# Reordered opening, split gate products and one-pass ternary signs in a pre-norm retention and ternary FFN kernel

**Trace summary.** The page is one execution under the profiler, slowest core; times in us unless marked ns, Lnnn a source line. Parts: engine busy times, 40 slices in busy tenths (PEclk is TensorE's granted clock), DMA queues, the critical chain, the costliest instruction groups (busy, mean ns, idle before and its releaser), DMA issues.

```text
span 210.9 us, 3633 instructions; the slowest of 8 cores (203.0 to 210.9 us)
## 1 busy us (share of the span) xinstructions
PE 195.7 (93%) x1301; PEld 132.5 (63%) x1301; DVE 160.3 (76%) x376; ACT 145.9 (69%) x228; POOL 168.1 (80%) x203
## 2 busy tenths in 40 slices
PE   7595999999999999999999999999999999699980
PEld 2243965577745768667765787567766775457670
DVE  0847765999799999799398665936399769767994
ACT  2245749998589856999396462956699988677920
POOL 3616393999896499998999999899979897976871
PEclk9999769999999999999999999999999999979997
DMA  4689910030000300000000000020000000200103
GB/s 141 126 231 331 299 48 0 2 100 4 0 3 0 99 0 3 2 0 0 3 0 0 3 0 0 20 83 0 3 3 2 0 3 0 99 0 3 50 27 122
DMA packets 7569, 9.54 MB, mean 45 GB/s; under 512 B 512, under 2 KB 6912, under 8 KB 7552
## 3 DMA queue, kind: packets, MB, share of 16 engines
q1 hardware_dynamic: 7408, 9.31, 14.7%
q10 hardware_dynamic: 144, 0.02, 0.1%
HBM read 7.22 MB, written 2.10 MB: 44 GB/s over the span
## 4 chain that ended last, share of the span: by engine, by line
PE 44%; DVE 12%; POOL 9%; issue 2%; ACT 1%; DVEq 0%; POOLq 0%
PE ring L1209 19%; PE acc L1209 17%; PE front L1191 2%; PE front L1209 2%; PE front L1306 2%; POOL x L382 2%; DVE g2T_lo L1024 2%; POOL h_res L468 2%; DVE bn L914 1%; DVE y L999 1%; DVE work L1010 1%; POOL h_res L466 1%; DVE ret L947 1%; POOL xhat L382 1%; POOL rstd L374 1%
## 5 line engine op out<-in xcount | busy, mean ns | idle before, releaser
L679 ACT ACTIVATE ring<-ring,b_full,w_scale 128x512 f32<-128x512 f32 x32 | 23.9, 748 | 19.8 <-PE ring L1209 19.8
L454 POOL TENSOR_TENSOR work<-work,square 128x512 f32<-128x512 f32 x26 | 33.0, 1270 | 4.0 <-ACT square L668 1.1
L1209 PE MATMUL acc<-w_hi,g1T_hi 128*128 128x256 f16 x128 | 34.9, 273 | 0.0
L1209 PE MATMUL acc<-w_hi,g1T_lo 128*128 128x256 f16 x128 | 34.9, 273 | 0.0
L1209 PE MATMUL acc<-w_lo,g1T_hi 128*128 128x256 f16 x128 | 34.9, 273 | 0.0
L1105 DVE SCALAR_TENSOR_TENSOR g1T_lo<-ring,part_inv,g1T_hi 128x512 f16<-128x512 f32 x32 | 23.4, 737 | 9.6 <-ACT g1T_hi L683 9.6
L1024 DVE SCALAR_TENSOR_TENSOR g2T_lo<-ring,gate_col,g2T_hi 128x512 f16<-128x512 f32 x32 | 23.8, 745 | 5.4 <-ACT square L668 2.8
L646 ACT ACTIVATE ring<-ring 128x512 f32<-128x512 f32 x32 | 19.0, 595 | 7.7 <-PE ring L1209 7.7
L1209 PE MATMUL ring<-xhT_hi,w_lo 128*128 128x512 f16 x64 | 24.2, 379 | 0.0
L1209 PE MATMUL ring<-xhT_hi,w_hi 128*128 128x512 f16 x64 | 24.2, 379 | 0.0
L713 ACT ACTIVATE g2T_hi<-ring,gate_col 128x512 f16<-128x512 f32 x32 | 22.0, 687 | 1.1
(11 more groups left out here) (232 smaller groups left out, 488.8 us busy)
## 6 DMA issues: line engine op xcount, KB each, us to landing
x_in<-x_dram SPq DMA_DIRECT2D x3, 512.0 KB, 5.4
out_dram<-y SPq DMA_DIRECT2D x6, 256.0 KB, 2.3
w_raw<-L_attn_W_dram SPq DMA_DIRECT2D x2, 512.0 KB, 8.2
x<-L_attn_W_dram SPq DMA_DIRECT2D x1, 1024.0 KB, 13.7
wfc_raw<-L_ffn_W_fc_dram SPq DMA_DIRECT2D x1, 1024.0 KB, 11.9
wproj_raw<-L_ffn_W_proj_dram SPq DMA_DIRECT2D x2, 512.0 KB, 10.8
rows<-rows_dram SPq DMA_DIRECT2D x1, 640.0 KB, 8.8
x_in<-x_dram SPq DMA_DIRECT2D x2, 256.0 KB, 4.0
```

The costliest lines, as they stand in the source:

```text
L454: pool.tensor_tensor(total, total, square[:, square_home(b, c)], ALU.add).then_inc(sq_added, 1)
L679: act.activation(g[:], g[:], ACT.Gelu_apprx_tanh, bias=b1_full[:, c:c + 1], scale=w1_scale[:, 0:1]).then_inc(gelu1, 1)
L1209: mm = pe.matmul(dst, lhsT, rhs, start=first and n == 0, stop=last and n == len(parts) - 1, **kw)
```

**Starting point.**

| | before |
|---|---|
| time, median of 3 runs | 209.62 us (209.53 to 234.34) |
| profiled execution, its slowest core (core 2) | span 210.9 us |
| cores of that execution | 203.0 to 210.9 us |
| PE / POOL / DVE / ACT busy, core 2 | 93% / 80% / 76% / 69% |
| core 2, granted TensorE clock at 15 to 20, 20 to 25, 25 to 30, 30 to 35 us | 1.00, 0.66, 0.71, 0.95 |
| core 5, the same stretches | 1.00, 1.00, 1.00, 1.00 |
| core 2, DMA share at 15 to 20 and 20 to 25 us | 0.98, 0.97 |

**Computes.**

```python
# x: (16, 1024, 256); core c takes x[2c:2c+2], 2048 tokens
x = x + attn(layernorm(x))       # no weight or bias
x = x + ffn(layernorm(x))

def attn(x):                     # H = 256, F = 1024
    sig = sigmoid(x @ W_ret + b_ret)
    ret = scan over the sequence: r_t = 0.5*sig_t + 0.5*r_(t-1), r_(-1) = 0
    h = layernorm(x + ret) * s1 + bias1
    f = gelu_tanh(h @ W1 + b1) @ W2 + b2
    return layernorm(h + f) * s2 + bias2

def absmean(W):                  # ternary weight
    g = mean(abs(W)) + 1e-6
    return sign(W/g) * minimum(round(abs(W/g)), 1)

def ffn(x):
    h = gelu_erf(x @ absmean(W_fc).T)
    h = layernorm(h) * ln_w + ln_b
    return h @ absmean(W_proj).T
```

**Change tried.**

- SyncE issues the load of x's block 1 ahead of both halves of W1, where it stood between them.
- ScalarE does the gates' tanh of block 0 between the two square sums of W1, where it stood behind both. W_proj's absolute sums move from the opening to chunks 2 and 3 of block 0. The sign pass loses its Relu (Sign of w + thr, and VectorE takes min(w > thr, sign)); all four halves are done in block 1, where two had been in block 0, and so are the four passes of VectorE, of which one had been in block 0.
- TensorE computes W1's totals directly (with s1 squared as weights), and takes the gates by the high parts first. The order of its opening is new, with other keep_warm counts.
- VectorE prepares block 0's inverse roots (variance plus epsilon, negated mean) in GpSimd's stead, and finds W1's root behind hs.

```diff
-WARM_START, WARM_X0, WARM_PARTS, WARM_RET, WARM_SUMS, WARM_XHAT = 15, 4, 5, 2, 3, 0
+WARM_START, WARM_X0, WARM_PARTS, WARM_GATES = 15, 4, 3, 4
 NORM_SCALE = 2.0 ** 10
...
-WARM_SCAN, WARM_BACK = 3, 3
-ABS_TOTALS_AT = 1
+WARM_SCAN = 1
+ABS_SUMS_AT, ABS_TOTALS_AT = (2, 3), 7
...
-BELOW_AT = {(0, 3): (0, 0), (0, 7): (0, 1), (1, 1): (1, 0), (1, 4): (1, 1)}
+SIGNS_AT = {(1, 0): (0, 0), (1, 1): (0, 1), (1, 4): (1, 0), (1, 5): (1, 1)}
...
             sp.wait_ge(x_first[1], 16)
+            load(1)
             weight(w1_raw[:, 0:1], W1[0:P, :], "W1_0")
-            load(1)
             weight(w1_raw[:, 1:2], W1[P:2 * P, :], "W1_1")
...
+                if from_vector(n, b):
+                    pool.wait_ge(eps_added[n], 1)
+                    pool.tensor_tensor(rstd[n][:], var_eps[n][:], expo[:], ALU.pow).then_inc(rs_done[n], 1)
+                    pool.wait_ge(negated[n], 1)
+                    pool.wait_ge(rs_done[n], 1)
...
-            def below(n, half):
+            def signs(n, half):
 
                 if (n, half) == (0, 0):
-                    act.wait_ge(nthr_ready, 1)
+                    act.wait_ge(abs_read, 1)
                 raw = (wfc_raw, wproj_raw)[n]
                 chunks = raw.shape[1] // 2
                 flat = raw[:, half * chunks:(half + 1) * chunks].rearrange("p c d -> p (c d)")
                 dst = scratch[n][:, half * F:(half + 1) * F]
-                act.activation(dst, flat, ACT.Sign, bias=nthr[:, n:n + 1], scale=-1.0).then_inc(signs_done, 1)
-                act.wait_ge(signs_done, 2 * n + half + 1)
-                act.activation(dst, dst, ACT.Relu).then_inc(below_done[n], 1)
+                act.activation(dst, flat, ACT.Sign, bias=thr[:, n:n + 1]).then_inc(signs_done[n], 1)
+
+            def w1_squares(kc):
+                act.wait_ge(loaded[f"W1_{kc}"], 16)
+                act.activation(w1_junk[:, kc], w1_raw[:, kc], ACT.Square, accum_out=w1_sq[:, kc:kc + 1])\
+                    .then_inc(sums_w1, 1)
 
             def w2_high(half):
                 cut = slice(half * FC // 2, (half + 1) * FC // 2)
@@ -693,8 +706,10 @@
                         high_parts(k + 1, x0T_hi, x0_transposed, x0_hi)
...
-                    if (k, c) in BELOW_AT:
-                        below(*BELOW_AT[k, c])
+                    if k == 0 and c in ABS_SUMS_AT:
+                        abs_sums_proj(ABS_SUMS_AT.index(c))
...
-            high_parts(0, x0T_hi, x0_transposed, x0_hi)
-            for kc in range(KC):
-                act.wait_ge(loaded[f"W1_{kc}"], 16)
-                act.activation(w1_junk[:, kc], w1_raw[:, kc], ACT.Square, accum_out=w1_sq[:, kc:kc + 1])\
-                    .then_inc(sums_w1, 1)
+            high_parts(0, x0T_hi, x0_transposed, x0_hi, ring_banks(0))
+            w1_squares(0)
             act.wait_ge(ret_scaled, 2)
             gates_tanh(0)
+            w1_squares(1)
             act.wait_ge(loaded["W2"], 16)
             act.activation(w2_junk, w2_raw.rearrange("p c n -> p (c n)"), ACT.Square,
                            accum_out=sq_sum[:, S_W2:S_W2 + 1]).then_inc(sums_w2, 1)
             high_parts(1, x0T_hi, x0_transposed, x0_hi, ring_banks(0))
-            act.wait_ge(w1_scaled, 2)
+            act.wait_ge(w1_scaled, 1)
             for kc in range(KC):
                 act.activation(w1_hi[:, kc], w1_raw[:, kc], ACT.Copy, scale=w1_inv[:, kc:kc + 1])\
                     .then_inc(w1_hi_done, 1)
+            high_parts(0, xhT_hi, xh_transposed, xh_hi, ring_banks(2))
             abs_sums_fc()
-            high_parts(0, xhT_hi, xh_transposed, xh_hi, ring_banks(2))
-            for half in range(2):
-                abs_sums_proj(half)
             act.wait_ge(w2_scaled, 1)
             w2_high(0)
 
@@ -782,9 +793,10 @@
                 for n, name in enumerate(("b1", "bias1", "ln_w", "ln_b")):
                     go(dve.tensor_reduce(out=small[:, n:n + 1], in_=column(name), axis=AX_X, op=ALU.max,
                                          apply_absolute_value=True))
-                go(dve.tensor_tensor(s1_sq[:], column("s1"), column("s1"), ALU.mult))
...
                 power_roots(slice(S_W1, S_W1 + 1), ring[2][:, 0:1])
 
             def w1_scales():
-                powers(slice(S_W1, S_W1 + 1), w1_scaled, 1)
-                dve.tensor_scalar(w1_inv[:], column("s1"), part_inv[:, S_W1:S_W1 + 1], None, ALU.mult)\
+                n = slice(S_W1, S_W1 + 1)
+                dve.tensor_scalar(w1_inv[:], column("s1"), ipow2[:, n], PART_SCALE * 2.0 ** -64, ALU.mult, ALU.mult)\
                     .then_inc(w1_scaled, 1)
-                link(dve.tensor_scalar(w1_scale[:], pow2[:, S_W1:S_W1 + 1], 1.0 / (NORM_SCALE * PART_SCALE), None,
-                                       ALU.mult))
+                go(dve.tensor_scalar(w1_scale[:], root[:, n], 2.0 ** 64 / (NORM_SCALE * PART_SCALE), None, ALU.mult))
+
...
-                dve.wait_ge(below_done[n], half + 1)
+                dve.wait_ge(signs_done[n], half + 1)
                 dve.scalar_tensor_tensor(flat_dst, flat, thr[:, n:n + 1], scratch[n][:, half * F:(half + 1) * F],
-                                         ALU.is_gt, ALU.subtract).then_inc(ternary_done, 1)
+                                         ALU.is_gt, ALU.min).then_inc(ternary_done, 1)
...
-            setup_parts = {(0, 0): [lambda: w2_low(1)], (0, 4): [lambda: ternary(0, 0)], (1, 0): [lambda: ternary(0, 1)],
-                           (1, 4): [lambda: ternary(1, 0)], (1, 6): [lambda: ternary(1, 1)]}
+            setup_parts = {(0, 0): [lambda: w2_low(1)], (0, 7): [thresholds], (1, 1): [lambda: ternary(0, 0)],
+                           (1, 2): [lambda: ternary(0, 1)], (1, 5): [lambda: ternary(1, 0)],
+                           (1, 6): [lambda: ternary(1, 1)]}
...
+            def root_inputs(n):
+
+                dve.wait_ge(st_ready[n], 1)
+                dve.tensor_scalar(var_eps[n][:], mv[n][:, :, 1], *VARIANCE[n], ALU.mult, ALU.add)\
+                    .then_inc(eps_added[n], 1)
+                dve.tensor_scalar(neg_mean[n][:], mv[n][:, :, 0], -1.0, None, ALU.mult).then_inc(negated[n], 1)
 
...
             aggregate_x(0)
+            root_inputs("x")
             small_columns()
+            normalise(0, x0, x_in[:, 0], "x", x0_first, X0_BY_VECTOR)
             retention_root()
-            normalise(0, x0, x_in[:, 0], "x", x0_first, X0_BY_VECTOR)
             retention_scale()
             retention_low()
-            low_parts(0, x0T_hi, x0T_lo, x0_hi, x0_lo)
+            low_parts(0, x0T_hi, x0T_lo, x0_hi, x0_lo, ring_banks(0))
             moments_x(1)
             aggregate_x(1)
-            w1_squares()
             scan(0)
-            w1_root()
-            residual_in(0, w1_scales)
+            residual_in(0, w1_root_and_scales)
+            root_inputs("h")
             hidden_sums()
             low_parts(1, x0T_hi, x0T_lo, x0_hi, x0_lo, ring_banks(0))
             normalise(0, xhat, hs, "h", xhat_first, XHAT_BY_VECTOR)
             w1_low()
             low_parts(0, xhT_hi, xhT_lo, xh_hi, xh_lo, ring_banks(2))
             hidden_scales()
-            thresholds()
             w2_low(0)
...
+            def w1_totals():
+
+                pe.wait_ge(columns_squared, 2)
+                pe.matmul(ring[2][:, COLUMNS_AT:COLUMNS_AT + 2], ones[:], sq_sum[:, S_B1:S_BIAS1 + 1],
+                          start=True, stop=True)
+                for kc in range(KC):
+                    pe.wait_ge(sums_w1, kc + 1)
+                    pe.matmul(ring[2][:, 0:1], s1_sq[:, kc:kc + 1].to_broadcast([P, P]), w1_sq[:, kc:kc + 1],
+                              start=kc == 0, stop=kc == KC - 1)
+                pe.matmul(ring[2][:, W1_RAW_AT:COLUMNS_AT], ones[:], w1_sq[:], start=True, stop=True)\
+                    .then_inc(totals_w1, 1)
+
+            def first_bias_products():
+
+                for kc in range(KC):
+                    pe.wait_ge(loaded[f"W1_{kc}"], 16)
+                pe.wait_ge(loaded["cols"], 16)
+                bias_products(0, BIAS_FIRST)
+
...
+            def gates_by_high(b, m):
+
+                cols_m = slice(m * P, (m + 1) * P)
+                if (b, m) == (0, 0):
+                    pe.wait_ge(wret_hi_done, 1)
+                for kc in range(KC):
+                    if m == 0:
+                        pe.wait_ge(x0_hi, nth(b, KC, kc + 1))
+                    products(front[m][:], ((wret_hi[:, kc, cols_m], x0T_hi[:, kc]),), first=kc == 0, last=False)
+                if (b, m) == (0, 0):
+                    pe.wait_ge(wret_lo_done, 1)
+                for kc in range(KC):
+                    products(front[m][:], ((wret_lo[:, kc, cols_m], x0T_hi[:, kc]),), first=False, last=False)
+
+            def gates_by_low(b, m):
+
+                for kc in range(KC):
+                    if m == 0:
+                        pe.wait_ge(x0_lo, nth(b, KC, kc + 1))
+                    mm = products(front[m][:], ((wret_hi[:, kc, m * P:(m + 1) * P], x0T_lo[:, kc]),),
```

(101 more changed lines are left out.)

**Predicted.** The opening was taken as bound by waits for DMA and each engine's queue order. About 4 us gained on a slow core, less 1.2 for the ternary pass, gave about 3 off the slowest: 206.4 us, range 203.6 to 209.4.

**After the run.** Run time went up by 2.7%.

The changed kernel takes 214.75 us (median of 5 runs, 213.73 to 214.85) against 210.04 us before: ratio 1.0272, 95% interval 1.0213 to 1.0331. By the medians it is slower by 4.7 us. The ratios and intervals here are of fast runs alone, since now and then an execution takes 25 to 28 us longer (234.34 us once among the five of the kernel before), while medians and ranges are of all runs.

A forecast was written before the change was run, and what follows sets the result against it.

The forecast's parts named there:

- tanh and hs earlier: Opening, slow core: with tanh ahead of W1's second square sum, the scan starts about 1.5 us sooner.
- with the clock less often down, some 2 more: Opening, slow core: transposes of xhat some 2 us sooner, with high products done ahead and the clock less often down.
- The prediction's own way to the other side: Opening: x ahead of W1 delays tanh, TensorE idles, clock drops, plus the added ternary pass: 211 us; no own chance given.
- the ternary work: Block 1: one more VectorE pass of 1.28 us ahead of the statistics GpSimd waits for, charged 1.2 us.
- W1's totals about 0.5 us sooner: Opening, slow core: W1's totals no longer wait for VectorE, a gain of about 0.5 us.
- about 1: Opening on a core like core 5, which did not wait: about 1 us earlier.
- 0 for ScalarE: Dropped Relus and moved absolute sums relieve ScalarE, which ends no long wait there: 0 us.
- it carries through: After b_full GpSimd works without a pause to xhat of block 1, so an earlier b_full moves block 1 by as much.

**Why the prediction was wrong.**

The prediction was 206.4 us, faster by 3; measured were 214.75 us, slower by 4.7. It rested on three steps: the opening ends 4 us earlier on a slow core, that carries through to the end, and the moved ternary work costs 1.2 us. Below, the end of the opening is the instruction b_full on VectorE, hs is the sum of x and the scan's result in block 0, and xhat of block 2 is its normalisation on GpSimd.

**The main cause.** The change's ternary schedule costs 3.0 us on every core, and its opening leaves TensorE at half its clock on the slow cores, which eats what the earlier tanh gained. Shown: with the ternary part alone put on the kernel before, the time went to 213.55 us (ratio 1.0182, 1.0101 to 1.0263) and the stretch from the end of the opening to xhat of block 2 from 49.5 to 52.5 us on all cores. With 24 matmuls on a constant added to the changed kernel's opening, the clock stayed at 1.00 and the time fell from 214.75 to 210.9 us (ratio to the kernel before 1.0272 and 1.0076). With both undone the kernel took 208.47 us (ratio 0.9961, 0.9922 to 0.9999).

**Right: tanh and hs earlier.** Ahead of W1's second square sum, tanh let hs start about 2 us earlier in the median (17.9 for 19.9 us) and 3.8 us earlier on the latest core (19.4 for 23.2 us), more than the 1.5 us forecast.

**Wrong: "with the clock less often down, some 2 more".** This is the step that turned the sign of the opening: 4 us earlier were forecast for its end on the slowest core, and it came at 35.3 us in both kernels. The clock was down on more of the way. The slowest core's TensorE idled 2.22 us before the first transposes back, and then had one-column bias products, small transposes and W1's totals; it was granted 0.50 from 20 to 30 us, where the slow core of before had 0.66 and 0.71. From hs to the end of the opening a core at full clock took 11.8 us and the slowest 15.9. The change had taken the number of matmuls on a constant from 37 to 27, and the prediction put no price on that. The Trainium skill, TensorE: Matmul & The Clock Gate, Part 1: The HAM clock gate, says that "the default state is throttled, and activity releases the throttle"; the run with the added matmuls agrees, 1.00 for 0.50 around the same work. Which of the idle time, the missing matmuls and the new order of the products brought the clock down was not tested apart: a core of the changed kernel idled 1.73 us at the same place and kept 1.00.

**The prediction's own way to the other side** had much of this chain: loading x's block 1 ahead of W1 delays W1's first half, tanh waits for it, TensorE idles and the clock drops, 211 us. On the slowest core ScalarE did wait 2.75 us for that half, where the slow core of before had found it there, and TensorE idled 2.22 us. It fell short because it took the clock to drop "as before" and the ternary work to cost one pass. The load of x put back alone was not run.

**Wrong: W1's totals about 0.5 us sooner.** They no longer waited for VectorE, but now stand behind the transposes back in TensorE's queue: they began at 20.65 us on the slowest core, where they had begun at 18.22. Even at full clock, hs to the end of the opening took 11.8 us where it had taken 10.9. The rows of two cores at full clock divide this 0.9 us, though no experiment does. W1's root now stands behind hs, where it had been found while VectorE waited for the transposes back, and the statistics of hs begin 2.2 us behind the start of hs for 1.8. And VectorE's three tiles of xhat took 1.96 us for 1.06, and TensorE idled 1.08 us for them. The earliest core's opening ended at 27.6 us for 29.1, so that the prediction's "about 1" for a fast core was near.

**Wrong in size: the ternary work.** The prediction charged one pass of 1.28 us, and 0 for ScalarE. Measured were 3.0 us. The pass is there in full. In block 1 VectorE ran without gaps, while taking it out of block 0 brought VectorE only 0.1 us: GpSimd's xhat of block 1 came 0.95 us earlier behind the end of the opening, but TensorE had waited only 0.30 us for it. ScalarE was not free: its sign pass of 1.14 us, now behind chunk 0 of block 1, held up the GELU of chunk 1, and VectorE idled 1.22 us; with that one pass issued at the end of block 0 the stretch fell by 1.0 us. The last 0.6 us agree with GpSimd's neg_mean, 1.19 for 0.54 us. It ended each time about 0.1 us behind a ternary pass on VectorE that ran beside it, and in the changed kernel it met that pass nearer its start; that was not tested alone. The Relus that the change saves brought nothing: with the one-pass signs in the old places and TensorE kept at 1.00 the stretch was 49.4 to 49.5 us, where it had been 49.5 to 49.7.

**Right: it carries through.** From xhat of block 2 to the end it is 124.3 to 124.4 us before and after, so every microsecond ahead of it reaches the end. The one exception, 126.1 us on the slowest core profiled of the kernel before, was granted 0.74 for a while there.

What stays open is how the 4.7 us divide in the time itself. The stretch gives 3.0; the remaining 1.7, a difference and no measurement, falls to the slowest core's opening. But the new opening with the ternary work put back measured 3.4 us over the kernel before, with an interval of 1.2 to 5.6, since the latest of eight cores decides and the openings scatter.

**What to carry to other kernels.**

Before moving a pass from one stage to another, ask which engine sets each stage: taking a ternary pass out of a stage where VectorE still had to wait for others brought 0.1 us here, and put into a stage where VectorE has no gap it cost all of itself, with ScalarE's part of it on top since that stood ahead of a GELU. When an opening's waits are made shorter, count also the matmuls that kept TensorE awake through them; 24 useless ones were worth 3.9 us here. With eight cores and late data judge an opening by the latest core and not by the median, for hs came 2 us earlier in the median and the latest end of the opening did not. For a cost that every core pays it is the other way round: the time of the latest core hid 0.9 us that the median of the eight spans showed in every execution.

**What the runs showed of the hardware.**

TensorE can count as busy and still be granted half its clock for long: 5.00 of 5.00 us busy at 0.50, twice in a row, while many of its instructions were one-column products and transposes of 128 columns. The same ternary pass took 1.28 us in most places, and two of them 4.59 us where GpSimd added to h_res beside them. A GpSimd instruction of 4 elements a partition, neg_mean, took 0.23 us where VectorE computed statistics, and 0.54 or 1.19 us where VectorE did a ternary pass; there it ended about 0.1 us behind that pass. In the changed kernel all eight cores had a granted clock of 1.00 from 90 to 150 us, with TensorE busy 59.8 to 60.0 of 60 us.
